# Experts whose hidden rows are clipped at minus their bias, with one constant row for all tiles

### What is the reference?

```python
indices = argmax(softmax(x @ Wr + br))          # one expert for each token
out = zeros_like(x)
for i in range(8):
    mask = (indices == i)[..., None]
    xi = x * mask
    h = relu(xi @ W1[i] + b1[i])
    out = out + (h @ W2[i] + b2[i])             # a token's row gets all eight experts' terms
x = x_before + tanh(g_ffn) * out                # x in the lines above is layernorm(x_before)
```

### What was edited?

With max(z, -b1) + min(b1, 0) for relu(z + b1), z being the product without bias, the hidden row is relu(z + b1) - relu(b1). The down product of that is the routed expert's term less its constant, so that the sum of all eight constants is the same row for every token. This row is made once (`sum_c`, already times tanh(g)). GpSimd adds it to the residual of every tile; the selecting product and its one-hot columns go. The eight small sums (8 columns of weights each) become one sum over 32 products in four column groups with 32 broadcast columns, and one more matmul adds the four groups. VectorE clips h (four instructions a tile) where ScalarE made the relu; ScalarE looks the expert up and copies w1 with the two forms of the bias (520 columns, 516 before) where VectorE did.

```diff
-    FB = F + FC
+    FB = F + 2 * FC
@@ GpSimd
+            pool.wait_ge(s["c_kept"], 1)
+
+            def add_sum(k):
+
+                pool.wait_ge(tile_loaded[k], 16)
+                pool.tensor_tensor(tile_places[k][:, 0:D], tile_places[k][:, 0:D], sum_c[:, :], ALU.add)\
+                    .then_inc(s["base_kept"], 1)
+                pool.wait_ge(s["base_kept"], k + 1)
+
+            add_sum(0)
             for k in range(TILES):
 
+                if k + 1 < TILES:
+                    add_sum(k + 1)
                 pool.wait_ge(s["y_kept"], k + 1)
...
@@ ScalarE
-            def relu(k):
+            def take_w1(k):
+
                 if k >= 2:
-                    act.wait_ge(s["y_ready"], k - 1)
-                for half in range(2):
-                    act.wait_ge(s["h_ready"], 2 * k + half + 1)
-                    for c in range(FC // 2):
-                        i = half * FC // 2 + c
-                        ins = act.activation(hT[:, k % 2, i * P:(i + 1) * P], h_bank(k, half)[:, c * P:(c + 1) * P],
-                                             ACT.Relu, bias=w1_tile[:, k % 2, F + i:F + i + 1])
-                    ins.then_inc(s["h_kept"], 1)
-
+                    act.wait_ge(s["h_kept"], 2 * (k - 1))
+                at = act.value_load(tile_w1[0:1, k:k + 1], min_val=0, max_val=(E - 1) * FB)
+                act.activation(w1_tile[:, k % 2, :], w1_flat[:, bass.ds(at, FB)], ACT.Copy).then_inc(s["w1_taken"], 1)
+
+            act.wait_ge(s["ld_w1"], 16 * w_loads)
+            act.wait_ge(s["b1T_kept"], 2)
+            take_w1(0)
+            take_w1(1)
             for k in range(-2, TILES):
                 if k + 2 < TILES:
                     keep_xs(k + 2)
-                if 0 <= k + 1 < TILES:
-                    relu(k + 1)
+                if k >= 0 and k + 2 < TILES:
+                    take_w1(k + 2)
@@ VectorE
+            dve.wait_ge(s["parts_ready"], 1)
+            dve.tensor_copy(parts_c[:, :], bank_q[:, 0:D]).then_inc(s["parts_kept"], 1)
...
+            dve.wait_ge(s["c_ready"], 1)
+            dve.tensor_scalar(sum_c[:, :], bank_q[:, P:P + D], tg[:, 1:2], None, ALU.mult).then_inc(s["c_kept"], 1)
+            def clip(k):
                 if k >= 2:
-                    dve.wait_ge(s["h_kept"], 2 * (k - 1))
-                at = dve.value_load(tile_w1[0:1, k:k + 1], min_val=0, max_val=(E - 1) * FB)
-                dve.tensor_copy(w1_tile[:, k % 2, :], w1_flat[:, bass.ds(at, FB)]).then_inc(s["w1_taken"], 1)
+                    dve.wait_ge(s["y_ready"], k - 1)
+                dve.wait_ge(s["w1_taken"], k + 1)
+                for half in range(2):
+                    dve.wait_ge(s["h_ready"], 2 * k + half + 1)
+                    for c in range(FC // 2):
+                        i = half * FC // 2 + c
+                        ins = dve.tensor_scalar(hT[:, k % 2, i * P:(i + 1) * P], h_bank(k, half)[:, c * P:(c + 1) * P],
+                                                w1_tile[:, k % 2, F + i:F + i + 1],
+                                                w1_tile[:, k % 2, F + FC + i:F + FC + i + 1], ALU.max, ALU.add)
+                    ins.then_inc(s["h_kept"], 1)
 
             def finish(k):
                 dve.wait_ge(s["y_ready"], k + 1)
+                dve.wait_ge(s["base_kept"], k + 1)
...
-            for k in range(-2, TILES):
-                if k + 2 < TILES:
-                    take_w1(k + 2)
-                if k == -1:
-                    dve.wait_ge(s["c_ready"], 1)
-                    dve.tensor_copy(c_x[:, :], bank_q[:, 0:D]).then_inc(s["c_kept"], 1)
+            for k in range(-1, TILES):
+                if k + 1 < TILES:
+                    clip(k + 1)
                 if k >= 0:
                     finish(k)
@@ TensorE
-                    mm = pe.matmul(bank_q[at:at + E, 0:D], others[:, n, :], w2_sb[:, n * D:(n + 1) * D], start=False,
-                                   stop=(n >= E * FC - 4))
-                mm.then_inc(s["c_ready"], 1)
+                    mm = pe.matmul(bank_q[at:at + COLS, 0:D], relu_b1[:, n:n + 1].broadcast_to([P, COLS]),
+                                   w2_sb[:, n * D:(n + 1) * D], start=False, stop=(n >= E * FC - 4))
+                mm.then_inc(s["parts_ready"], 1)
+
+            def sum_of_parts():
+                pe.wait_ge(s["parts_kept"], 1)
+                pe.matmul(bank_q[:, P:P + D], mean_32[:, :], parts_c[:, :], start=True, stop=True)\
+                  .then_inc(s["c_ready"], 1)
...
             def down(k):
                 pe.wait_ge(s["h_kept"], 2 * k + 1)
-                if k == 0:
-                    pe.wait_ge(s["c_kept"], 1)
                 if k >= 2:
                     pe.wait_ge(s["y_kept"], k - 1)
                 off = pe.value_load(tile_w2[0:1, k:k + 1], min_val=0, max_val=(E - 1) * F)
                 dst = y_bank(k)[:, 0:D]
-                pe.matmul(dst, sel[:, k:k + 1].broadcast_to([P, P]), c_x[:, :], start=True, stop=False)
```

More of the change, by code:

```diff
@@ L175, in gated_xattn_moe @@
         tile_w2 = sb("tile_w2", [P, TILES], I32)
[L176 to L179, removed]
+        parts_c = sb("parts_c", [P, D])
+        sum_c = sb("sum_c", [P, D])
+        quarter = sb("quarter", [E, P])
+        mean_32 = sb("mean_32", [P, P])
         b1_rows = sb("b1_rows", [E * FC, P])
-        others = sb("others", [P, E * FC, E])
+        relu_b1 = sb("relu_b1", [P, E * FC])
         b2_rows = sb("b2_rows", [E, D])
@@ L202, in gated_xattn_moe @@
             x1_made xnT_made xnT_kept logits_made rank_made misc_filled misc_emptied
-            onehot_ready slot_ready padded rows_sent tile_rows_ready tile_sel_ready
-            b_turned b1T_kept others_ready c_ready c_kept
+            onehot_ready slot_ready padded rows_sent tile_rows_ready
+            b_turned b1T_kept relu_b1_ready parts_ready parts_kept c_ready c_kept base_kept
             xs_turned xs_kept w1_taken h_ready h_kept y_ready y_kept out_stored""".split()
@@ L425, in tile_constants @@
                 then_wait(pool.iota(tile_p[:, :], pattern=[[P, TILES]], base=0, channel_multiplier=0, **small))
[L426 to L432, removed]
+                then_wait(pool.memset(quarter[:, :], 0.25))
+                then_wait(pool.memset(mean_32[:, :], 1.0 / COLS))
                 consts.append(made[0])
@@ L832, in cut @@
                    .then_inc(s["tile_rows_ready"], 1)
-                dve.tensor_scalar(sel[:, :], tile_e[:, :], E - 1.0, e_of_p[:, 0:1], ALU.min, ALU.is_equal)\
-                   .then_inc(s["tile_sel_ready"], 1)
             def experts_biases():
@@ L840, in experts_biases @@
                 b1T = bank_q[:, 0:E * FC]
-                dve.tensor_copy(w1_sb[:, :, F:FB], b1T.rearrange("p (e c) -> p e c", c=FC)).then_inc(s["b1T_kept"], 1)
-                dve.scalar_tensor_tensor(out=others[:, :, :], in0=b1T[:, :, None].broadcast_to([P, E * FC, E]), scalar=0.0,
-                                         in1=others[:, :, :], op0=ALU.max, op1=ALU.mult).then_inc(s["others_ready"], 1)
+                by_expert = b1T.rearrange("p (e c) -> p e c", c=FC)
+                dve.tensor_scalar(w1_sb[:, :, F:F + FC], by_expert, -1.0, None, ALU.mult).then_inc(s["b1T_kept"], 1)
+                dve.tensor_scalar(w1_sb[:, :, F + FC:FB], by_expert, 0.0, None, ALU.min).then_inc(s["b1T_kept"], 1)
+                dve.tensor_scalar(relu_b1[:, :], b1T, 0.0, None, ALU.max).then_inc(s["relu_b1_ready"], 1)
             take = {"x": keep_later_x, "project": residual, "logits": route, "rank": place}
@@ L952, in _ @@
             cut()
-            def take_w1(k):
+            dve.wait_ge(s["c_ready"], 1)
+            dve.tensor_scalar(sum_c[:, :], bank_q[:, P:P + D], tg[:, 1:2], None, ALU.mult).then_inc(s["c_kept"], 1)
+            def clip(k):
                 if k >= 2:
-                    dve.wait_ge(s["h_kept"], 2 * (k - 1))
-                at = dve.value_load(tile_w1[0:1, k:k + 1], min_val=0, max_val=(E - 1) * FB)
-                dve.tensor_copy(w1_tile[:, k % 2, :], w1_flat[:, bass.ds(at, FB)]).then_inc(s["w1_taken"], 1)
+                    dve.wait_ge(s["y_ready"], k - 1)
[8 more added lines that the diff above has]
+                    ins.then_inc(s["h_kept"], 1)
             def finish(k):
                 dve.wait_ge(s["y_ready"], k + 1)
+                dve.wait_ge(s["base_kept"], k + 1)
                 dve.scalar_tensor_tensor(out=y_out(k), in0=y_bank(k)[:, 0:D], scalar=tg[:, 1:2],
                                          in1=tile_places[k][:, 0:D], op0=ALU.mult, op1=ALU.add).then_inc(s["y_kept"], 1)
-            dve.wait_ge(s["ld_w1"], 16 * w_loads)
-            dve.wait_ge(s["b1T_kept"], 1)
-            for k in range(-2, TILES):
-                if k + 2 < TILES:
-                    take_w1(k + 2)
-                if k == -1:
-                    dve.wait_ge(s["c_ready"], 1)
-                    dve.tensor_copy(c_x[:, :], bank_q[:, 0:D]).then_inc(s["c_kept"], 1)
+            for k in range(-1, TILES):
+                if k + 1 < TILES:
```

(19 more changed lines are left out.)

### Where does the old version spend its time?

The page is one execution under the profiler, slowest core; times in us unless marked ns, Lnnn a source line. Parts: engine busy times, 40 slices in busy tenths (PEclk is TensorE's granted clock), DMA queues, the critical chain, the costliest instruction groups (busy, mean ns, idle before and its releaser), DMA issues.

```text
span 156.8 us, 3216 instructions
## 1 busy us (share of the span) xinstructions
PE 143.6 (92%) x1046; PEld 118.7 (76%) x1046; DVE 91.6 (58%) x251; ACT 76.7 (49%) x191; POOL 71.0 (45%) x87
## 2 busy tenths in 40 slices
PE   5799999799999999999999999989787999999950
PEld 5578788577777787779766686677786999999940
DVE  0655995989767767648986378485930333333210
ACT  3137948358566365673346834311005566655710
POOL 4271845688793403332253522616500255544460
PEclk9999999999999999999999999999569999999996
DMA  4850100964919639379369350010135444000000
GB/s 130 212 150 14 37 5 3 327 176 162 302 51 313 191 99 312 98 191 298 86 184 286 95 178 2 0 67 35 70 101 136 119 113 124 26 24 29 16 4 0
DMA packets 20676, 18.67 MB, mean 119 GB/s; under 512 B 2708, under 2 KB 18816, under 8 KB 20660
## 3 DMA queue, kind: packets, MB, share of 16 engines
q1 hardware_dynamic: 18180, 16.09, 36.1%
q0 software_dynamic: 864, 1.58, 3.0%
q10 hardware_dynamic: 1616, 0.79, 2.1%
HBM read 8.10 MB, written 10.59 MB: 119 GB/s over the span
## 4 chain that ended last, share of the span: by engine, by line
PE 79%; DMA 7%; DVE 4%; POOL 3%; issue 3%; ACT 1%; SPq 0%; ACTq 0%; POOLq 0%
PE bank_pv L1117 9%; PE bank_s L1069 6%; PE bank_s L1099 5%; PE bank_s L1100 4%; PE bank_s L1101 4%; PE bank_s L1266 4%; PE bank_pv L1266 4%; PE bank_q L1282 4%; PE bank_misc L1282 4%; PE bank_pv L1121 4%; PE bank_misc L1130 3%; DMA wk_sb<-in_L_xattn_W_k_dram 3%; DMA routed<-rows,slot 2%; PE bank_q L1028 2%; DMA probs<-routed 2%
## 5 line engine op out<-in xcount | busy, mean ns | idle before, releaser
L440 POOL TENSOR_TENSOR p_sum<-probs 128x512 f32<-128x512 f32 x16 | 20.4, 1276 | 33.6 <-ACT probs L582 31.3
L582 ACT ACTIVATE probs<-bank_s,mask_bias 128x512 f32<-128x512 f32 x32 | 21.5, 682 | 8.4 <-PE bank_s L1101 8.4
L734 DVE TENSOR_REDUCE maxima<-bank_s 128x2 f32<-128x512 f32 x32 | 20.5, 683 | 2.3 <-PE bank_s L1069 2.1
L1117 PE MATMUL bank_pv<-probs,v_sb 128*64 128x256 f32 x128 | 17.3, 392 | 0.0
L499 POOL DMA_INDIRECT out_dram<-a_place,probs x7 | 7.5, 1065 | 16.6 <-DVE a_place L964 16.6
L960 DVE COPY w_tile<-w_sb 128x516 f32 x15 | 6.4, 429 | 13.2 <-issue 7.9
L632 ACT ACTIVATE xsT<-bank_s 128x128 f32<-128x128 f32 x15 | 4.1, 278 | 19.8 <-PE bank_s L1256 19.8
L1099 PE MATMUL bank_s<-q_hi,ctx_hi 97*128 97x512 f32 x32 | 13.6, 426 | 0.0
L726 DVE TENSOR_TENSOR q_lo<-bank_q,q_hi 96x512 fp32r<-96x512 f32 x13 | 8.9, 685 | 7.6 <-ACT q_hi L551 7.6
L1069 PEld LDWEIGHTS bank_s<-ctx_mask,q_hi 97*128 97x128 f32 x64 | 8.8, 189 | 5.7 <-issue 2.9
L1069 PE MATMUL bank_s<-ctx_mask,q_hi 97*128 97x256 f32 x64 | 12.0, 304 | 0.9 <-DVE maxima L734 0.8
(11 more groups left out here) (220 smaller groups left out, 344.0 us busy)
## 6 DMA issues: line engine op xcount, KB each, us to landing
routed<-pad SPq DMA_DIRECT2D x13, 642.5 KB, 6.2
w_sb<-in_L_ffn_W_dram SPq DMA_DIRECT2D x4, 768.0 KB, 6.9
rows<-routed SPq DMA_DIRECT2D x8, 128.5 KB, 2.1
w_sb<-in_L_ffn_W_dram SPq DMA_DIRECT2D x2, 512.0 KB, 4.8
probs<-routed SPq DMA_DIRECT2D x6, 128.5 KB, 2.2
x_sb<-in_x_dram SPq DMA_DIRECT2D x2, 256.0 KB, 5.5
ctx_sb<-in_ctx_dram ACTq DMA_DIRECT2D x1, 384.0 KB, 7.8
wq_sb<-in_L_xattn_W_q_dram ACTq DMA_DIRECT2D x1, 256.0 KB, 3.1
```

The source lines that it names most:

```text
L440: pool.tensor_tensor(p_sum[:, n % 2, :], probs[:, n % 2, 0, :], probs[:, n % 2, 1, :], ALU.add)\
L582: act.activation(probs[:, n % 2, jb, :], bank_s2[i % 2][:, :], ACT.Exp, bias=mask_bias[:, b * JB + jb:b * JB + jb + 1]).then_inc(s["exp_do ...
L734: dve.tensor_reduce(maxima[:, b, 2 * hp:2 * hp + 2, ib], bank_s1[n % 2][:, :].rearrange("p (h j) -> p h j", h=2), AX.X, ALU.max)\
L1117: pe.matmul(dst[DH * k:DH * (k + 1), 0:S], v_sb[:, b % 2, jb, h * DH:(h + 1) * DH], probs[:, n % 2, jb, k * S:(k + 1) * S], start=(jb == 0 ...
```

### What were the times without the change?

| | |
|---|---|
| median of three runs | 159.09 us (158.76 to 159.76) |
| the profiled execution | 158.5 us, span 156.8 us |
| busy share of the span: TensorE, VectorE, ScalarE, GpSimd | 92%, 58%, 49%, 45% |
| the expert loop, first transpose to last store | 118.0 to 153.2 us |
| tiles | 15 |

### Did it help?

The edit cost 4.4% of the run time.

| | before | after |
|---|---|---|
| median | 158.93 us (4 runs, 158.03 to 159.76) | 166.07 us (4 runs, 165.62 to 166.12) |
| ratio | | 1.0445, 95% interval 1.0384 to 1.0505 |
| span of the profiled execution | 156.8 us | 164.3 us |
| busy share: TensorE, VectorE, ScalarE, GpSimd | 92%, 58%, 49%, 45% | 87%, 64%, 43%, 46% |

The account below looks back on a forecast made before the run. TensorE bounded the kernel before at 2.12 us a step; after, a ring through ScalarE of 2.78 us would add 0.66 over 13 steps, 8.6 us less about 0.3. Forecast 167.0 us, 162.0 to 172.5 in 8 of 10 cases.

Parts of the forecast that it names:

- TensorE bounds the loop at 2.12 us a step: Loop over 15 expert tiles: no gap between up products; removing the 0.22 us selecting product would leave 1.90 us a step.
- ScalarE's copy of w1 would stand behind the eviction of the transpose: Tile loop: ScalarE evicts the turned tile, then copies its w1; the eviction begins 1.32 us after the previous tile's up products.
- The ring's terms: Per tile step: 1.32 us from up products to eviction, 0.28 eviction, 0.58 register load, 0.60 copy; 2.78 us together.
- With the register load wholly ahead: Tile loop: if the load of the copy's address ran wholly ahead, the ring would still be 2.20 us.
- A loss of 8.6 us over 13 steps, less 0.3: Tile loop: 0.66 us more than 2.12 in each of 13 steps, less about 0.3 for the last two tiles' selecting products.
- a clock falling in the loop's pauses: TensorE's new pauses in the loop: if its granted clock fell, up products would stretch and the time pass 170 us.
- 0.3 us back from the selecting products of the last two tiles: Last two tiles: their selecting products, no longer needed, would give back about 0.3 us.
- VectorE at 1.76 us a step: VectorE in the loop: result and four clips at 0.351 us each, an estimate on the high side, off the path.
- The way to the other side: ScalarE's lookup and copy hide behind 0.89 us of down products: step 1.90, time 156.0 us; over 1% faster had chance 0.06.

### Why was the prediction right, and where it was not?

The main cause of the slower time is the order of ScalarE's work. In each step of the tile loop it first evicts the next tile's transpose and only then loads the address of that tile's w1 and copies it, so that the next up products wait for a ring of 2.64 us where TensorE alone had needed 2.12. Twelve steps at 0.52 us make 6.2 us of the 7.5 us by which the profiled span grew. With those two pieces of ScalarE's work in the other order, and nothing else changed, the step fell to 1.90 us for the first half of the loop and the kernel from 166.07 to 160.99 us, from 4.5% to 1.3% above the kernel before.

Point by point:

- *TensorE bounds the loop at 2.12 us a step; without the selecting product it would need 1.90.* So it was: with the copy ahead of the eviction the weight loads of successive tiles start 1.90 us apart.
- *ScalarE's copy of w1 would stand behind the eviction of the transpose, and that behind the up products of the tile before.* Shown. A third place for w1 left the step at 2.64 us, so the copy was not waiting for a free place, though the profile named VectorE's clips as what ended its wait. The Trainium skill, "TensorE: Matmul & The Clock Gate", section "Architectural detail: the array is 16× 32×32, not 1× 128×128", says that ScalarE and VectorE take their queues strictly in order. By that rule the order of two independent pieces of work is enough to make the ring, and the run with the order turned agrees: 2.64 to 1.90 us.
- *The ring's terms.* Forecast were 1.32 + 0.28 + 0.58 + 0.60 = 2.78 us; measured were 1.31 + 0.28 + 0.34 + 0.64 + 0.07 = 2.64. The term that was mis-sized is the register load of the address, taken over at 0.58 from the gap ahead of VectorE's copy in the kernel before; on ScalarE it showed as 0.34. The copy at 0.64 instead of 0.60, and 0.07 from its end to the next up products, which was not counted, gave a part of it back.
- *With the register load wholly ahead, the ring would be 2.20 us.* With the load moved ahead of the eviction it was 2.18, the time 160.63 us; by then the end of the chain ran through GpSimd.
- *A loss of 8.6 us over 13 steps, less 0.3.* Added to the median of 159.09 us that gives 167.4, not the 167.0 stated; the other 0.4 is not accounted for. The twelve steps after the first made 6.2 us. The first step alone made 1.12 us, 0.97 more in length than the later ones; in it TensorE ran at a granted clock of 0.53. That was not in the sum; a clock falling in the loop's pauses was named as a risk, but the pauses of the loop, 0.49 us each, left the clock at 1.00. The low clock came at the loop's start, after 3.5 us with hardly a matmul. So the ring came out 0.14 us a step shorter than forecast and the first step longer; that these two misses in size partly cancelled, and brought 167.0 within 1 us of the 166.07 measured, is luck.
- *0.3 us back from the selecting products of the last two tiles.* It did not come: the stretch from the last up products to the end grew by 0.05 us. (Two such products at 0.22 make 0.44 us, and the chain of the kernel before went through only one of the two.) VectorE's program puts the clips of the last tile ahead of the result of the last but one, and the chain's end waits for them. The tail of the kernel after in its chain of waits:

```profile
155.82 0.38 DVE a_place L974
156.20 0.27 issue
156.47 0.72 DVE a_place L974 x2
157.19 0.27 DVE x_sb L982
```

- *VectorE at 1.76 us a step, said to be on the high side.* It has about 1.80, so the price was not on the high side: one clip is recorded at 0.406 us, not 0.351. That is still under 1.90, and off the path of the kernel after.
- *The way to the other side: with the copy hidden, 1.90 us a step and 156.0 us.* This step failed. It left GpSimd out of the account. An addition of 0.48 us, 0.79 until the next indirect store and 0.99 of store make 2.26 us a tile, more than the 2.12 of the kernel before. With the copy ahead of the eviction the kernel took 160.99 us, its chain running through GpSimd; only with the additions left out as well, so that the constant row never reaches the output, did it take 156.01. So the change as it stands does not win with ScalarE's two pieces merely turned round. Of the store the Trainium skill, "DMA: Bandwidth & Descriptors", section "SWDGE vs HWDGE vs iDMA", says that for a DMA issued from GpSimd a program on GpSimd's own cores works out the descriptors. The trace agrees in so far as recorded stores and additions do not overlap there: with the copy ahead of the eviction an addition starts 0.02 us after the store ahead of it ends (131.41 to 131.43). The 0.79 us is another matter. By the program GpSimd waits for its own addition before it turns to the next store, and the 0.79 begins when the addition has ended (131.91 to 132.70). In the kernel before, the last two stores lie only 0.30 us apart (151.95 to 152.25), since the 0.80 us ahead of the second began at 151.46, while the first still ran: a part of that time can run beside a store. Whether the additions would fit without that wait, no run tried. The chain of waits of the kernel before, at its end, leaves the first of the two stores 0.48 us after its start:

```profile
150.97 0.48 POOL out_dram L499
151.46 0.80 issue
152.25 0.98 POOL out_dram L499
```

What stays open: why the lower clock level fell into the loop's first step in the profile after (and with the copy ahead of the eviction, 3.53 us), and into the wait ahead of it in the profiles with three places for w1 and with the additions left out (first steps 2.65 and 2.67 us). The medians of those two lie 1.2 and 0.7 us under that of the kernel after, but they were not run side by side with it.

### What carries over to other kernels?

Before work is moved to an engine with free time, write down its program order there and walk the ring once: what must have happened before the moved piece may start, and what waits for it. A register load in front of a dynamic address belongs on that ring, and can be issued earlier. Then price every engine's whole step, with the time ahead of a DMA that shows only as idle: here a busy share of 45% hid that of a step of 2.12 us GpSimd's store took 1.07 and the time from VectorE's result to that store 0.79. That leaves 0.26 us, and GpSimd got 0.48 more, in an order that puts the addition, 0.79 and the store one behind the other.

### What did the runs show of the hardware?

- A register load between two ScalarE instructions left a gap of 0.34 us, but moving it ahead of both was worth 0.45 us a step: with the address known the second instruction's recorded span starts 0.11 us before the first one's ends.
- GpSimd's indirect store of 128 rows of 512 bytes took 0.99 us as recorded (1.07 in the kernel before), and 0.79 us passed from what released it to its start, which the profile counts as idle; two stores whose data were ready lay 0.30 us apart.
- A wait's named releaser can be one that was not waited for: VectorE's clips were named ahead of the copy of w1, but with a third place for w1 the step stayed 2.64 us.
